# VectorE's program for the first product woven, and the block form from the third pair of output tiles on

**Profiler page.** One profiled execution on the slowest core, in us unless ns is written; L12 is line 12 of the kernel. 1 busy time (PEld: TensorE's weight loads), 2 busy tenths in 40 slices (PEclk: granted clock), 3 DMA queues, 4 the chain that ended last, 5 costly groups with the idle time before them and its releaser, 6 DMA issues.

```text
span 949.7 us, 16817 instructions; the slowest of 8 cores (946.7 to 949.7 us)
## 1 busy us (share of the span) xinstructions
PE 889.5 (94%) x6656; PEld 628.9 (66%) x6714; DVE 652.5 (69%) x879; ACT 141.0 (15%) x192; POOL 83.9 (9%) x123
## 2 busy tenths in 40 slices
PE   0659899999999999999999999999999999999998
PEld 0225566667676666676666777777777777777776
DVE  4013688899888888888873999665565666655665
ACT  0643000011111111111111220111110000101110
POOL 5200111000110111001000000000000000000000
PEclk9989999999999999999999999999999999999999
DMA  9999999999999999999943617666777766666641
GB/s 136 166 165 160 167 172 173 163 171 169 151 145 153 154 156 155 165 152 163 142 90 63 108 18 156 124 130 135 136 137 137 137 123 119 121 121 120 125 120 48
DMA packets 43117, 129.31 MB, mean 136 GB/s; under 512 B 2976, under 2 KB 7584, under 8 KB 43040
## 3 DMA queue, kind: packets, MB, share of 16 engines
q0 software_dynamic: 31344, 111.16, 73.5%
q1 hardware_dynamic: 11696, 17.08, 5.3%
HBM read 222.60 MB, written 16.78 MB: 252 GB/s over the span
## 4 chain that ended last, share of the span: by engine, by line
PE 72%; DVE 11%; DMA 6%; issue 5%; another core or an unknown queue 4%; DVEq 0%; POOL 0%; POOLq 0%
PE pbanks L979 21%; PE pbanks L970 14%; PE pbanks L969 14%; PE pbanks L974 8%; PE pbanks L975 7%; PE pbanks L859 7%; DMA W<-w_in 6%; DVE MK L466 2%; DVE fb L654 1%; DVE W L608 1%; DVE MK L467 1%; PE pbanks L879 1%; DVE W L497 1%; DVE MK L468 1%
## 5 line engine op out<-in xcount | busy, mean ns | idle before, releaser
L969 PE MATMUL pbanks<-X,W 128*128 128x258 bf16 x1096 | 245.0, 271 | 4.1 <-DVE fb L710 3.4
L970 PE MATMUL pbanks<-X,W 128*128 128x258 bf16 x1096 | 245.1, 274 | 0.0
L979 PE MATMUL pbanks<-X,W 128*128 128x512 bf16 x720 | 164.0, 379 | 1.5
L859 PE MATMUL pbanks<-X,W 128*128 128x344 bf16 x864 | 135.4, 315 | 20.2 <-DMA X<-xt_in 17.4
L974 PE MATMUL pbanks<-X,W 128*128 128x256 bf16 x632 | 141.1, 273 | 0.0
L975 PE MATMUL pbanks<-X,W 128*128 128x256 bf16 x632 | 141.0, 273 | 0.0
L859 PEld LDWEIGHTS pbanks<-X,W 128*128 128x128 bf16 x864 | 83.6, 99 | 68.1 <-issue 27.5
L979 PEld LDWEIGHTS pbanks<-X,W 128*128 128x128 bf16 x748 | 72.1, 98 | 78.8
L969 PEld LDWEIGHTS pbanks<-X,W 128*128 128x128 bf16 x1096 | 107.4, 98 | 20.2 <-issue 5.4
L970 PEld LDWEIGHTS pbanks<-X,W 128*128 128x128 bf16 x1096 | 104.9, 96 | 16.0
L466 DVE TENSOR_TENSOR MK<-MK 128x2048 bf16<-128x2048 bf16 x32 | 39.1, 1220 | 58.0 <-DMA MK<-mk_in 58.0
(11 more groups left out here) (199 smaller groups left out, 1032.6 us busy)
## 6 DMA issues: line engine op xcount, KB each, us to landing
W<-w_in POOLq DMA_DIRECT2D x32, 1056.0 KB, 13.0
MK<-mk_in POOLq DMA_DIRECT2D x32, 1024.0 KB, 12.4
W<-w_in POOLq DMA_DIRECT2D x30, 1024.0 KB, 16.9
yt_out<-fb SPq DMA_DIRECT2D x40, 256.0 KB, 8.4
X<-xt_in POOLq DMA_DIRECT2D x16, 512.0 KB, 37.6
yt_out<-XE SPq DMA_DIRECT2D x23, 256.0 KB, 11.7
W<-w_in POOLq DMA_DIRECT2D x8, 256.0 KB, 51.5
W<-a_in POOLq DMA_DIRECT2D x1, 1024.0 KB, 8.9
```

The source lines that it names most:

```text
L859: ins = t.matmul(piece(slot, c), lhs(i, kt), src[:, kt, PC * c:PC * (c + 1)], start=start, stop=stop, skip_group_check=True)
L969: t.matmul(bank(acc[0])[:, 0:EC], lw, row[:, 0:EC], start=start, stop=stop, skip_group_check=True)
L970: return t.matmul(bank(acc[1])[:, 0:EC], lw, row[:, TH // 2:TH // 2 + EC], start=start, stop=stop, skip_group_check=True)
L979: return t.matmul(bank(acc), lw, row, start=start, stop=stop, skip_group_check=True)
```

**Old kernel.**

| what | before |
|---|---|
| time, median of 3 runs | 952.55 us (951.05 to 953.67) |
| profiled execution: its own time, its span on the slowest core | 951.23 us, 949.7 us |
| TensorE busy, VectorE busy (share of the span) | 94%, 69% |
| TensorE's wait for the masked weight tile 3 | 2.3 us, once |
| TensorE's waits for a folded mask (block_sums, L873) | 4.3 us in 4 waits, from 90 to 570 us |
| VectorE's waits for a mask to land (L466) | 9.3 us in 4 waits, from 90 to 570 us |
| one x sum over both parts (L641: X, then XE) | 2.28 + 0.69 us |
| direct eviction (L532, L537, L538) | 1.29 + 1.23 + 1.23 us |
| masking one weight tile (L494, L497) | 0.29 + 2.29 us |
| three weight sums of a pair (L622 to L624) | 0.82 + 0.83 + 0.82 us |

**Reference program.**

```python
block_mask = mask.reshape(nb, 32, kb, 32).astype(float32).sum(axis=(1, 3)) > 0
w_masked = weight * repeat(repeat(block_mask, 32, axis=0), 32, axis=1)
x = x + layernorm(x) @ w_masked.T              # first product, 4096 x 4096
h = layernorm(x)
combine = softmax of the 2 largest of 8 router logits h @ W_router.T
x = x + h @ W_base.T + b_base + 2 * sum over experts of (h @ A.T) * combine @ B.T
```

**Change tried.**

`PW` goes from 4 to 2: output tiles 4 to 7 are made as two block pairs, not directly. Weight tile 3 is loaded and masked in quarters, as 1 and 2 were. In the loop over block pairs VectorE's program is one interleaved order: the folding steps of the masks (`fold_mask`) stand between steps of the eviction, waits on VectorE's own results are put behind other work (`mark`, `need`), the end of a pair's eviction is the head of the next round, and the bank of product 4 is given back ahead of the other steps. ScalarE's squares stand one place later, the x sums are spread otherwise, and TensorE waits for them one by one. The diff's core:

```diff
-PW = 4
+PW = 2
...
         def w_landed(i):
 
-            return 16 * (i // NWB + (0 if i % NWB in (1, 2) else 1))
+            return 16 * (i // NWB + (1 if i % NWB == 0 else 0))
...
             load_quarters(2)
-            for n in range(3, NW + 4):
+            load_mask(3)
+            load_quarters(3)
+            for n in range(4, NW + 4):
                 load_mask(n)
...
             for p in range(PW, HT):
                 m = p - PW + 1
-                squares(2 * p - 2)
                 a.wait_ge(mP1, m)
                 if p == PW:
-                    a.wait_ge(sX1, NW)
+                    a.wait_ge(sX1, NW - 1)
+                else:
+                    a.wait_ge(mQf, m - 1)
                 a.activation(halves(m11), duo(0, 1), AF.Copy).then_inc(mP1c, 1)
                 a.wait_ge(mU2, m)
                 a.wait_ge(sX1, 2 * p)
                 a.activation(halves(mu2), duo(0, 1), AF.Copy).then_inc(mU2c, 1)
-                squares(2 * p - 1)
+                squares(2 * p - 2)
                 a.wait_ge(mP5, m)
                 a.activation(m12, bank(4), AF.Copy).then_inc(mP5c, 1)
+                squares(2 * p - 1)
...
+            def fold_mask(n, wide):
+                m = MK[:, n % 2, :]
+                if wide == 2048:
+                    v.wait_ge(sM[n % 2], 16 * (n // 2 + 1))
+                if wide == 128:
+                    v.wait_ge(sBd, n - 1)
+                    v.tensor_tensor(ms[:, n % 2, :], m[:, 0:128], m[:, 128:256], op=ALU.add).then_inc(sRed, 1)
+                    return None
+                return mark(v.tensor_tensor(m[:, 0:wide], m[:, 0:wide], m[:, wide:2 * wide], op=ALU.add))
...
-                v.scalar_tensor_tensor(as3(tt_[:]), as3(nbc[:]), colsum(slot), pieces3(slot),
+                to = uu_ if n == NW - 1 else tt_
+                v.scalar_tensor_tensor(as3(to[:]), as3(nbc[:]), colsum(slot), pieces3(slot),
                                        op0=ALU.mult, op1=ALU.add).then_inc(sEv, 1)
 
...
             evict1_psum(1)
-            mask_weights(3)
+            compare_quarters(3)
+            mask_quarters(3, (0, 1))
             evict1_sum(1)
+            mask_quarters(3, (2, 3))
             v.wait_ge(sWr, 16)
...
                 v.wait_ge(sMk, 2 * p)
-                if p > PW:
-                    v.wait_ge(mU2, p - PW)
-                    v.wait_ge(mP5, p - PW)
                 own(v.tensor_tensor(mS1[:, at], a21, a22, op=ALU.add))
...
             for n in range(3, NW):
@@ -659,60 +688,112 @@
                 evict1_sum(n - 1)
                 mask_weights(n + 1)
                 reduce_mask(n + 2)
-                if n < 7:
-                    x_sums(n - 2)
+                if n == 3:
+                    x_sums(1)
+                if n == NW - 1:
+                    x_sums(2)
+            evict1_psum(NW - 1)
             mask_weights(NW + 1)
-            evict1_psum(NW - 1)
             masked_sums(PW)
             evict1_sum(NW - 1)
+            x_sums(3)
+            x_sums(4)
 
             def same(ap):
                 return ap
 
-            for p in range(PW, HT):
-                m = p - PW + 1
-                last = p == HT - 1
-                cs1, cs2 = m11[:, 2 * EC - 2:2 * EC - 1], bank(1)[:, EC - 2:EC - 1]
-                if not last:
-                    reduce_mask(2 * p + 2)
+            cs1, cs2 = m11[:, 2 * EC - 2:2 * EC - 1], bank(1)[:, EC - 2:EC - 1]
+
+            for p in range(PW, HT + 1):
+                m, q = p - PW + 1, p - 1
+                tail, body, ahead = p > PW, p < HT, p < HT - 1
+                if tail:
+                    v.wait_ge(mP4, m - 1)
+                    v.scalar_tensor_tensor(m22, nbc[:, H2], cs2, m22, op0=ALU.mult, op1=ALU.add)
+                    v.wait_ge(mCf, m - 1)
+                    v.scalar_tensor_tensor(halves(m21), halves(nbc[:, H1]), cs2, duo(0, 1)[:, :, 0:TH // 2],
+                                           op0=ALU.mult, op1=ALU.add).then_inc(mAf, 1)
+                    v.scalar_tensor_tensor(m12, nbc[:, H2], cs1, m12, op0=ALU.mult, op1=ALU.add).then_inc(mQf, 1)
+                if ahead:
+                    f = fold_mask(2 * p + 2, 2048)
+                if tail:
+                    v.wait_ge(mAf, m - 1)
+                    r21 = times_rbc(m21, H1, same)
+                    r22 = times_rbc(m22, H2, same)
+                    v.wait_ge(mQf, m - 1)
+                    r12 = times_rbc(m12, H2, same)
+                if ahead:
+                    need(f)
+                    f = fold_mask(2 * p + 2, 1024)
+                if tail:
+                    need(r21)
+                    plus_x(m21, 2 * q + 1, H1, same)
+                    need(r12)
+                    plus_x(m12, 2 * q, H2, same).then_inc(sX1, 1)
+                    need(r22)
+                    plus_x(m22, 2 * q + 1, H2, same).then_inc(sX1, 1)
+                if not body:
+                    break
+                if ahead:
+                    need(f)
+                    f = fold_mask(2 * p + 2, 512)
                 masked_sum4(p)
+                if ahead:
+                    need(f)
+                    f = fold_mask(2 * p + 2, 256)
                 v.wait_ge(mP2, m)
                 v.wait_ge(mP1c, m)
                 v.tensor_tensor(halves(m11), halves(m11), duo(*acc_b), op=ALU.add).then_inc(mBf, 1)
+                if ahead:
+                    need(f)
+                    fold_mask(2 * p + 2, 128)
                 v.wait_ge(mBf, m)
-                own(v.scalar_tensor_tensor(data(m11), halves(nbc[:, H1]), cs1, data(m11), op0=ALU.mult, op1=ALU.add))
+                r11 = mark(v.scalar_tensor_tensor(data(m11), halves(nbc[:, H1]), cs1, data(m11),
+                                                  op0=ALU.mult, op1=ALU.add))
+                if ahead:
+                    f = fold_mask(2 * p + 3, 2048)
+                need(r11)
+                r11 = times_rbc(data(m11), H1, halves)
+                if ahead:
+                    need(f)
+                    f = fold_mask(2 * p + 3, 1024)
+                need(r11)
                 v.wait_ge(mP5, m)
-                x1_part(data(m11), 2 * p, H1, halves)
-                if not last:
+                plus_x(data(m11), 2 * p, H1, halves)
+                if ahead:
                     compare(2 * p + 2)
+                    need(f)
+                    f = fold_mask(2 * p + 3, 512)
+                    need(f)
+                    f = fold_mask(2 * p + 3, 256)
+                    need(f)
+                    fold_mask(2 * p + 3, 128)
                     multiply(2 * p + 2)
-                    reduce_mask(2 * p + 3)
+                    compare(2 * p + 3)
+                    multiply(2 * p + 3)
                 v.wait_ge(mU3c, m)
                 v.wait_ge(mD, m)
                 v.tensor_tensor(m22, m22, bank(5), op=ALU.add).then_inc(mDf, 1)
+                if ahead:
+                    lo = 128 * k_first(p + 1)
+                    at = slice(lo - 128 * KM, 128 * (HT - KM))
+                    u, l = W[:, (2 * p + 2) % NWB], W[:, (2 * p + 3) % NWB]
+                    a11, a21, a22 = u[:, lo:2048], l[:, lo:2048], l[:, 2048 + lo:4096]
+                    v.wait_ge(sMk, 2 * p + 2)
+                    v.wait_ge(mU2, m)
+                    v.wait_ge(mP5, m)
+                    f = mark(v.tensor_tensor(mS1[:, at], a21, a22, op=ALU.add))
                 v.wait_ge(mDf, m)
                 v.wait_ge(mP5c, m)
-                own(v.tensor_tensor(m22, m22, m12, op=ALU.add))
-                if not last:
-                    compare(2 * p + 3)
-                    multiply(2 * p + 3)
-                    masked_sums(p + 1)
+                r22 = mark(v.tensor_tensor(m22, m22, m12, op=ALU.add))
+                if ahead:
+                    need(f)
+                    v.tensor_tensor(mS2[:, at], mS1[:, at], a11, op=ALU.subtract)
+                    v.tensor_tensor(a21, a11, a21, op=ALU.subtract).then_inc(sMs, 1)
+                need(r22)
                 v.wait_ge(mP3, m)
                 v.wait_ge(mU2c, m)
                 v.tensor_tensor(halves(m12), data(mu2), halves(bank(4)), op=ALU.add).then_inc(mCf, 1)
-                v.wait_ge(mCf, m)
-                own(v.scalar_tensor_tensor(m12, nbc[:, H2], cs1, m12, op0=ALU.mult, op1=ALU.add))
-                if p < KM + KX:
-                    x1_part(m12, 2 * p, H2, same).then_inc(sX1, 1)
-                v.wait_ge(mP4, m)
-                v.scalar_tensor_tensor(halves(m21), halves(nbc[:, H1]), cs2, duo(0, 1)[:, :, 0:TH // 2],
-                                       op0=ALU.mult, op1=ALU.add)
-                v.scalar_tensor_tensor(m22, nbc[:, H2], cs2, m22, op0=ALU.mult, op1=ALU.add).then_inc(mAf, 1)
-                if p >= KM + KX:
-                    x1_part(m12, 2 * p, H2, same).then_inc(sX1, 1)
-                v.wait_ge(mAf, m)
-                x1_part(m21, 2 * p + 1, H1, same)
-                x1_part(m22, 2 * p + 1, H2, same).then_inc(sX1, 1)
 
...
             for n in range(1, NW):
```

(40 more changed lines are left out.)

**Effect.** New time over old: 1.0086, so slower.

| | before | after |
|---|---|---|
| time, median | 951.84 us (951.05 to 953.67) | 960.48 us (959.95 to 961.3) |
| ratio, 95% interval | 1 | 1.0086 (1.0075 to 1.0098) |
| span of the profiled execution, slowest core | 949.7 us | 958.9 us |
| mean granted clock, slowest core | 0.994 | 0.982 |

What follows compares the result with a forecast made beforehand. VectorE was taken to set the pace from 106 to about 310 us. With 21 us of early idle and pairs of 26.6 us, pair 8 came at 307.3 against 301.4, 5.9 us later: 958.5 us, range 950 to 966.

Steps and rivals of the forecast that it cites:

- the slower case: Whole kernel: the change makes it slower, chance 0.70; faster had 0.15 and within 0.3% had 0.15.
- Pair 8 was forecast 5.9 us late: Pair 8, before its statistics: reached at 307.3 us after the change against 301.4 before.
- the sum: From direct tile 3's stalls to pair 8: first block pair ends near 174.3, five more at 26.6 us reach 307.3.
- the weaving brings block pairs to 26.6 us: Loop over block pairs: a block pair needs 26.6 us in the woven program, a direct pair 28.5.
- the first block pair ends late: Start of the block pairs: VectorE's serial work ends near 159.4, so the first block pair ends near 174.3 us.
- 21 us in four waits: TensorE idle in direct tile 3 and the first block pair: 5.5, 2, 4.5 and 8.7 us.
- The stall of 2 us forecast for mask 5: Direct tile 3, step 30: TensorE wants mask 5, folded only at 134.2 us, and idles 2 us.
- 2.3 us wait for weight tile 3: TensorE ahead of direct tile 3: this 2.3 us wait was counted as removed by the change.
- The upper bound on what weaving can bring: From 180 to 315 us: weaving can at most remove TensorE's idle time, about 7 us, 3.3 at the block pairs' start.

**Why the prediction was right, and where it was off.**

The main cause of the 8.6 us is a run of VectorE that the change made and put on the path: from mask 5's landing at 132.6 us to mask 6's fold at 160.4 us it works 27.8 us in one piece, 11.6 us of them x sums (sums of blocks of x, which the block form needs once), and TensorE can't go on past the block sums of mask 6 until it ends. With two of the x sums left out the kernel was 7.9 us faster; with three of them moved into VectorE's earlier waits for masks it was 6.8 us faster, at the same work (954.17 us, ratio 1.0015 to the kernel before), and only 1.4 us were left of the loss.

What the change is worth, part by part, each from a ratio to the kernel before: the woven loop and the quarters, at four direct pairs and with the x sums between the direct tiles, gave 2.0 us (ratio 0.9979). The x sums at the end of the direct tiles cost 6.0 us at four direct pairs and 6.8 us at two. The two early block pairs cost 3.4 to 4.2 us net. -2.0 + 6.8 + 3.4 is 8.2 us, the ratio 1.0086 of the change; as differences of the same ratios they must add up to it. Why the early pairs cost is read from the traces and was not tested by itself: they want masks and weights sooner, and these land no sooner. With the three x sums moved, TensorE still stood 6.7 to 7.2 us for mask 4 and 4.8 us for mask 6.

Point by point:

- Direction and size: 958.5 us were predicted and 960.48 measured, within 950 to 966; the slower case had 0.70. Pair 8 was forecast 5.9 us late and was 9.5 us late. That the total is only 2.0 us off is in part luck: the sum stood on 952.55 us for the kernel before, whose median with two more runs is 951.84, and 0.4 us of the lateness were made up behind pair 8.
- That the weaving brings block pairs to 26.6 us held: 26.6 us in the trace, and with VectorE's and ScalarE's loops not woven 27.67 us and 6.8 us more time.
- That the first block pair ends late because VectorE's work in series ends late held. The run was summed to 28.5 us and took 27.8.
- The idle time of TensorE at this start was put at 21 us in four waits. It was 15.8 us in three, and the step that failed here is that the sum gave such a wait no price beyond its length: behind each wait TensorE ran at half clock (1.2 instead of 2.4 GHz), 1.8 us more for 36 matmuls, 2.3 us for 22 (215 against 111 ns from one to the next) and 2.1 us for 12 (4.66 against 2.59 us). Only the last lies on the path; it is 2.1 of the 3.6 us by which the late arrival of pair 8 was under-sized. The first two had the other effect: TensorE came later to its next waits, and these grew shorter.
- The other 1.5 us of it are 1.7 for mask 5's landing, 0.5 from the end of mask 6's fold through its block sums, left out of the sum, and -0.7, by which VectorE's run was shorter than summed. Mask 5 was taken to land at 130.9 us as before, and landed at 132.6. On this core (core 6) 1.2 of the 1.7 us were there at mask 3's landing, and the quarter loads of weight tile 3 are issued behind that mask; 0.2 came in the step from mask 3's fold to mask 4's, in which they land, and 0.3 in the next. In the mean of the cores it is otherwise: mask 3 is 0.2 us late, that step grew from 12.4 us (seven cores; on the eighth the fold did not wait for the landing) to 13.4 us (eight cores), and the next stayed, 12.2 and 12.2. This points to 1.0 us for four quarter loads in place of one whole one; but no run took the quarters away alone, and it is not shown.
- The stall of 2 us forecast for mask 5 in direct tile 3 did not come: the stall of 5.95 us for mask 4 and the half clock behind it brought TensorE to its place after the mask was folded. With the block sums of both masks put later in TensorE's order its stalls moved and the time did not (ratio 1.0086 again), so the waits in tile 3 were no part of the loss, though the prediction counted them in its 21 us.
- The prediction counted TensorE's 2.3 us wait for weight tile 3 as removed. It went from tile 3, but at four direct pairs, where this can be measured, it came back at tile 4: TensorE waited there 1.8 to 2.4 us for the masked weights on all eight cores, at half clock behind it on six, and was 3.0 us later than before in tile 5 (mean of the cores).
- The upper bound on what weaving can bring, 7 us from 180 to 315 us, was not reached: at four direct pairs it brought 4 us by pace. The first pair itself took no longer than before where the clock stayed up (23.1 against 23.2 us from the statistics within tile 7 to those of the first pair), and 1.3 to 1.6 us longer on the four cores where it fell.

On the half clock, the Trainium skill, "TensorE: Matmul & The Clock Gate", Part 1, says that the array's clock is either 1.2 or 2.4 GHz and is taken down when the array has been idle, and gives N / 1.2 GHz as the time from one cold matmul to the next. An estimate by it for 258 columns is 215 ns. The trace agrees: 215 ns behind the 4.03 us wait, at a granted clock of 0.50, and 111 ns later in the same product, at 1.00. On the quarters, the Trainium skill, "DMA: Bandwidth & Descriptors", Bandwidth, advises loads of 1 MiB or more, as small ones move their bytes at a lower rate. The trace agrees in direction, as far as it can show it without a run of its own: the step between the masks is 1.0 us longer in the mean where four loads of 256 KB stand for one of 1 MB.

**What to carry to other kernels.**

When a stage's form is changed so that it wants its inputs sooner, list what the feeding engine does between the last input's landing and the first result that the bound engine can't do without, and take everything out of that list that could run while it waits for a landing. Idle time of the bound engine ahead of the end of such a run is no gain to be had; only the end of the run moves the time. Weaving an engine's program raises its pace where the pace is the limit. A wait for one input that is taken away, as that for weight tile 3 here, comes back at the next input if that one is ready no sooner.

**What the hardware showed that was not expected.**

A wait of TensorE can cost more than its length, and the length alone does not tell whether it will. Waits of 4.8 and 5.8 us ahead of the same 12 matmuls were followed by 5.33 and 4.87 us for them (the change with three x sums moved, and the change itself), against 2.75 us where it had not waited. With four direct pairs and the x sums between the direct tiles, every core waited 2.15 us at that place: four of them then took 2.75 us and four 4.13 to 4.44 us. In the same kernel seven cores waited 2.2 to 2.4 us ahead of the same 69 matmuls: six took 11.8 to 11.9 us behind it and one 10.22. In the kernel before, a wait of 2.3 us before direct tile 3 left the granted clock of core 6 at 1.00 from 112 to 124 us.
